# Row buffers kept from stage to stage, gsum zeroed between the loads, and the experts' shares spread by DMA through DRAM

## The chip, the cores and the metric

One core of one Trainium2 chip runs the whole program. The time is the device time of one execution in microseconds; the median of three executions is given. Five engines work side by side, each in the order of its own instructions, and meet only through semaphores: TensorE (PE; its weight loads are PEld), VectorE (DVE), ScalarE (ACT), GpSimd (POOL) and SyncE (SP), which here does nothing but issue DMAs. GpSimd issues the indirect DMAs (gathers and scatters). Work data is in SBUF (128 partitions), results of matmuls in eight PSUM banks of 128 x 512 float32.

## The reference

x has 10000 rows (nodes) of 512 float32; src and dst list 10000 edges, sorted by dst. Cut to what matters:

```python
h = layernorm(x)                                    # rows, no affine part
xn = batchnorm(h, norm1_g, norm1_b)                 # statistics over all 10000 rows
agg = segment_sum(xn[src], dst) / maximum(deg, 1)   # sum over the edges into each node
conv = relu(agg @ W_conv + b_conv)
attn = linear_attention(h, Wq, Wk, Wv, proj) @ Wo   # one graph, positions 0..63 only
z = batchnorm(conv + attn + h, norm2_g, norm2_b)    # statistics over all rows again
x1 = x + z
y = layernorm(x1)
w, chosen = top_k(y @ Wg + bg, 2); comb = onehot(chosen) * softmax(w)     # 8 shares per row
hid_e = relu(y @ W1[e] + b1[e])                     # 8 experts, 64 wide
out = x1 + sum_e comb[e] * (hid_e @ W2[e] + b2[e]) + 0.5 * (relu(y @ Ws1 + bs1) @ Ws2 + bs2)
```

Attention touches only the first 64 rows. The two batch norms need all rows before any row can go on, and this cuts the program into its stages. The kernel splits float32 factors into a high and a low part (`_high`, `_low`) and sums three matmuls in place of one.

## The kernel before, in words

`gnn_moe_kernel` (L109) runs three blocks one after another, with eight PSUM banks shared.

**`scan_and_edges` (L133).** x is read in 20 quads of 4 tiles (128 rows each) into a ring of six slots of 1 MB (L161). For each row ScalarE and VectorE form the layer norm; TensorE sums rows and squares (`add_x` L863, `add_squares` L871, some squares by POOL, L417) for the first batch norm. SP loads the quads (L311, L317) and zeroes the sums `gsum` in DRAM, 4 row tiles with each of the first `ZERO_WITH_X` = 8 quads (L263, L324) and the rest in one burst behind the last load. POOL gathers the source rows of edge tiles (L423), the first four steps' at the quads of `GATHERS_AT` (L264). Forty edge steps of 256 edges follow, the first of them begun within the scan: rows with equal destination are added by matmuls (L979), multiplied by W_conv (L997), and POOL adds them to `gsum` by an indirect DMA (`edge_step` L454, L460); it waits first for both rows_ready of the step, then for the scatters of the step before. `Wo` is loaded by SP at step 8 (L386) into the ring, which the scan has left by then, and TensorE waits for it at L1035.

**`combine_nodes` (L1076).** 20 groups of four tiles (512 rows; the last has 272 rows in three tiles) with three buffers each for `sum_in`, `x_in` and `z_rows`. SP issues for each group load_sums (L1149), load_x (L1157) and save of z to the DRAM buffer `zbuf` (L1167). VectorE takes degrees and aggregates (L1340), and combines with the bias and h to z (L1352); TensorE transposes flags (L1436), multiplies by the bias (L1446) and sums z (L1452) and its squares (L1459) for the second batch norm. The weights of the experts are loaded behind the first save. POOL builds `pick` tables (L1233 to L1241), from which VectorE makes `pick_expert` at group 15 (L1384, L1387): a matrix that copies expert shares to the 64 partitions of each expert. A tail turns the sums into `bn2_rows` (L1427).

**`experts` (L1505).** Again 20 groups, one step each. SP's step (L1603): load x two groups ahead (`rows`, four buffers), z three ahead (`z_in`, two), then store of the group before. The first loads of z and x stand ahead of the loop (L1611). POOL scales z (L1637), does the power for the layer norm (L1629) and the low half of hidden (L1651). VectorE: x + z (L1758), the shift (L1767), statistics (L1775), low parts of y (L1801), the top two (L1870 to L1895), weigh (L1855), output (L1812). ScalarE: layer norm (L1672), high parts of y (L1681), logits_T (L1706), shared relu (L1710), relu (L1697), the copy of the transposed shares (L1727), hidden_high (L1702). TensorE in one step of group i:

```python
hidden gate, chunk 0 (L1952); logits transposes (L2020); y transposes 0, 1 of i + 1 (L1943)
output(i - 1, 0), output(i - 1, 1) (L1993); comb transposes (L2028); transposes 2; chunk 1
spread(0) (L1968); output 2; transposes 3; chunk 2; spread(1); output 3; spread(2); chunk 3; spread(3)
```

`spread(c)` multiplies `pick_expert` by the eight shares of each row, so that VectorE's `weigh(c)` finds in PSUM, beside each hidden value of the chunk's two experts, its share. There is one PSUM bank for it, so spread(c + 1) waits for weigh(c). The order on VectorE of step i is: low parts 0, 1 of i + 1; x + z of i + 2; weigh(0); low 2; shift 0, 1; output 2; low 3; shift 2; statistics; weigh(1); shift 3; statistics; output 3; weigh(2); weigh(3).

Of the kernel before, what the change touches and what calls it, by code (L numbers as in the profile page):

```python
# [21 lines left out]
F32 = mybir.dt.float32  # L22
# [14 lines left out]
class Sizes:  # L37
    def __init__(self, t):
# [25 lines left out]
        assert self.D == 512 and self.E == self.N and self.M == 256 and self.DH == self.F == 64  # L64
# [44 lines left out]
def gnn_moe_kernel(nc, t, out):  # L109
    z = Sizes(t)  # L110
    gsum = nc.dram_tensor("gsum", [z.ZT * P, z.RW], F32, kind="Internal").ap()
    zbuf = nc.dram_tensor("zbuf", [z.NG * z.GN, z.D], F32, kind="Internal").ap()
    with ExitStack() as ctx:
# [9 lines left out]
        bn2_rows = sb("bn2_rows", [P, 2, z.D])  # L123
        with ExitStack() as scope:
            scan_and_edges(nc, scope, z, t, bank, ident, node_affine, attn_rows, bn1, bias_rows, gsum)
        ew = ExpertWeights(z, sb)
        with ExitStack() as scope:
            combine_nodes(nc, scope, z, t, bank, ident, node_affine, attn_rows, bias_rows, bn2_rows, ew, gsum, zbuf)
        with ExitStack() as scope:
            experts(nc, scope, z, t, bank, ident, bn2_rows, ew, zbuf, out)  # L130


def scan_and_edges(nc, scope, z, t, bank, ident, node_affine, attn_rows, bn1, bias_rows, gsum):  # L133
# [27 lines left out]
    ring = sb("ring", [P, 6 * QT * D])  # L161
# [101 lines left out]
    ZERO_WITH_X = 8  # L263
    GATHERS_AT = {13: 0, 15: 1, 17: 2, 18: 3}  # L264
# [43 lines left out]
    def _(sp):  # L308
# [549 lines left out]
    def _(pe):  # L858
# [176 lines left out]
        pe.wait_ge(wo_loaded, 16)  # L1035
# [23 lines left out]
class ExpertWeights:  # L1059
# [7 lines left out]
    def __init__(self, z, sb):  # L1067
# [7 lines left out]
        self.pick_expert = sb("pick_expert", [P, z.HC, P], F32R)  # L1075


def combine_nodes(nc, scope, z, t, bank, ident, node_affine, attn_rows, bias_rows, bn2_rows, ew, gsum, zbuf):
# [18 lines left out]
    pick = [sb(f"pick{k}", [COMB, HC, P]) for k in range(2)]  # L1097
    no_weight = sb("no_weight", [P, HC * P])
# [3 lines left out]
    x_in = sb("x_in", [P, AHEAD, GT, D])  # L1102
    z_rows = sb("z_rows", [P, AHEAD, GT, D])
# [29 lines left out]
    PE_SQUARES = sum(len(group_tiles(z, i)) - len(group_tiles(z, i)) // 2 for i in range(NG))  # L1133
    POOL_SQUARES = TILES - PE_SQUARES

    def tile_count(i, tiles):
        return GT * i + tiles
# [3 lines left out]

    def whole_tiles(i):
        return sum(n == P for n in group_tiles(z, i))
# [4 lines left out]
    def _(sp):  # L1148
        def load_sums(i):  # L1149
            tiles, s = group_tiles(z, i), i % AHEAD  # L1150
            if i >= AHEAD:
                sp.wait_ge(z_ready, tile_count(i - AHEAD, GT))
            sp.dma_start(sum_in[:, s, 0:len(tiles), :],
                         gsum[i * GN:i * GN + len(tiles) * P, :].rearrange("(t p) d -> p t d", p=P)
                         ).then_inc(sum_loaded[s], 16)

        def load_x(i):  # L1157
            whole, s = whole_tiles(i), i % AHEAD
            if i >= AHEAD:
                sp.wait_ge(h_ready, tile_count(i - AHEAD, GT))  # L1160
            sp.dma_start(x_in[:, s, 0:whole, :],
                         x[i * GN:i * GN + whole * P, :].rearrange("(t p) d -> p t d", p=P)
                         ).then_inc(x_loaded[s], 16)
            if whole < len(group_tiles(z, i)):
                sp.dma_start(x_in[0:z.REST, s, whole, :], x[i * GN + whole * P:z.N, :]).then_inc(x_loaded[s], 16)

        def save(i):  # L1167
            tiles, s = group_tiles(z, i), i % AHEAD
            sp.wait_ge(z_ready, tile_count(i, len(tiles)))
            sp.dma_start(zbuf[i * GN:i * GN + len(tiles) * P, :].rearrange("(t p) d -> p t d", p=P),  # L1170
                         z_rows[:, s, 0:len(tiles), :]).then_inc(z_saved[s], 16)
# [44 lines left out]
        for s in range(AHEAD):  # L1216
            sp.wait_ge(z_saved[s], 16 * len(range(s, NG, AHEAD)))

    @block.gpsimd
    def _(pool):  # L1220
# [12 lines left out]
        nc.gpsimd.memset(pick[0][:], 1.0)  # L1233
        po.then(nc.gpsimd.memset(pick[1][:], 1.0))
        for k in range(2):
            po.then(nc.gpsimd.affine_select(out=pick[k][:], in_=pick[k][:], compare_op=ALU.is_ge, fill=0.0,
                                            base=k * NE * F, pattern=[[P, HC], [1, P]], channel_multiplier=-F))
            last = nc.gpsimd.affine_select(out=pick[k][:], in_=pick[k][:], compare_op=ALU.is_ge, fill=0.0,
                                           base=F - 1 - k * NE * F, pattern=[[-P, HC], [-1, P]],
                                           channel_multiplier=F)  # L1240
        last.then_inc(tables, 1)  # L1241
        nc.gpsimd.memset(square_sum[:], 0.0).then_inc(pool_summed, 1)
        for i in range(NG):
            for tile, n in enumerate(group_tiles(z, i)):
                if on_pool(tile):
                    pool.wait_ge(square_ready, tile_count(i, tile + 1))
                    pool.wait_ge(pool_summed, 2 * i + tile // 2 + 1)
# [6 lines left out]
    def _(act):  # L1254
        def layernorm(i, tile):
            n, s = group_tiles(z, i)[tile], i % AHEAD
            if tile == 0:
                act.wait_ge(x_loaded[s], 16 * (i // AHEAD + 1) + (16 if i == NG - 1 else 0))
            if i > 0:
                act.wait_ge(z_ready, tile_count(i - 1, tile + 1))  # L1260
            a = GT * i + tile
            nc.scalar.activation(h[0:n, tile, :], x_in[0:n, s, tile, :], ACT.Identity,
                                 bias=node_affine[0:n, a, 1:2], scale=node_affine[0:n, a, 0:1]).then_inc(h_ready, 1)

        def transposed_flags(i):
            width = sum(group_tiles(z, i))
# [803 lines left out]
```

## Time and profile before

| | |
|---|---|
| median of 3 executions | 1376.65 us (1376.57 to 1376.93) |
| the profiled execution: its own time, its span | 1371.48 us, 1369.7 us |
| TensorE / VectorE / ScalarE / GpSimd busy | 88% / 66% / 47% / 46% |
| DMA moved | 223.54 MB, mean 163 GB/s |

```profile
PE   5978789999999957777772799999999999999998
PEclk9999899999999979999995899999999999999999
DMA  9946978878887659999945222222223332222111
GB/s 345 371 176 219 379 152 153 153 142 147 149 156 138 87 137 317 344 337 333 306 175 184 92 81 105 93 93 93 93 108 109 129 116 92 92 92 85 52 58 48
```

Each column is one fortieth of the span, 34 us. A digit is a busy share in tenths; PEclk is the granted clock of TensorE; DMA is the mean busy share of the 16 DMA engines. The scan fills the first five columns, the edge steps go on to column 15, combining covers columns 16 to 21 (DMA at 9), and the experts the rest (PE at 9).

### The profile page before, as it was taken

How to read it: one execution, taken by the hardware profiler on the slowest of the kernel's cores; microseconds unless marked ns; L12 is line 12 of the kernel's file. 1: busy time of each engine (PE TensorE's matmuls, PEld its weight loads, DVE VectorE, ACT ScalarE, POOL GpSimd, SP SyncE). 2: the span in 40 equal slices, each digit the busy share in tenths (PEclk: the TensorE clock that was granted, in tenths of full speed). 3: DMA queues.
4: the chain of work that ended last, by engine and by line, in shares of the span. 5: the costliest groups of instructions: out<-in, count | busy, mean ns of one | idle time of the engine just before them, and what ended most of it. 6: DMA issues, size and time to landing. Idle time of an engine off the chain costs nothing. (4 is left out here: it accounts for less than half of the span.)

```text
span 1369.7 us, 16655 instructions
## 1 busy us (share of the span) xinstructions
PE 1201.0 (88%) x5315; PEld 829.8 (61%) x5315; DVE 909.0 (66%) x2392; ACT 650.4 (47%) x1050; POOL 632.7 (46%) x509
## 2 busy tenths in 40 slices
PE   5978789999999957777772799999999999999998
PEld 1312478777777821121111588888888888888886
DVE  7577577767677535667656777777766677777632
ACT  3364556655556505566541444444444444444441
POOL 5798366767777432233233353333343443333321
PEclk9999899999999979999995899999999999999999
DMA  9946978878887659999945222222223332222111
GB/s 345 371 176 219 379 152 153 153 142 147 149 156 138 87 137 317 344 337 333 306 175 184 92 81 105 93 93 93 93 108 109 129 116 92 92 92 85 52 58 48
DMA packets 119391, 223.54 MB, mean 163 GB/s; under 512 B 14745, under 2 KB 19893, under 8 KB 119312
## 3 DMA queue, kind: packets, MB, share of 16 engines
q1 hardware_dynamic: 101392, 180.02, 38.0%
q0 software_dynamic: 17920, 42.61, 17.5%
q8 instruction: 33, 0.54, 0.2%
q14 instruction: 46, 0.38, 0.1%
HBM read 137.89 MB, written 84.71 MB: 163 GB/s over the span
## 5 line engine op out<-in xcount | busy, mean ns | idle before, releaser
L1651 POOL TENSOR_TENSOR hid_low<-work,hid_high 128x512 fp32r<-128x512 f32 (+1 forms) x80 | 107.9, 1348 | 365.5 <-ACT hid_high L1702 365.5
L460 POOL DMA_INDIRECT gsum<-arena,scatter_at x80 | 128.4, 1604 | 84.7 <-DMA gsum<-arena,scatter_at 52.2
L1952 PE MATMUL bank<-y_high,w_in_high 128*128 128x512 f32 (+1 forms) x400 | 160.1, 400 | 1.4 <-DVE y_low L1801 1.4
L1993 PE MATMUL bank<-w_out_high,hid_high 128*128 128x512 f32 (+1 forms) x395 | 157.5, 399 | 0.7 <-issue 0.7
L1952 PE MATMUL bank<-y_high,w_in_low 128*128 128x512 f32 (+1 forms) x400 | 156.9, 392 | 0.0
L1952 PE MATMUL bank<-y_low,w_in_high 128*128 128x512 f32 (+1 forms) x400 | 156.6, 392 | 0.0
L1452 PE MATMUL bank<-z_rows,ones 128*1 128x512 f32 (+1 forms) x158 | 84.4, 617 | 48.9 <-DVE z_rows L1352 47.2
L997 PE MATMUL bank<-w_high,sum_high 128*128 128x512 f32 x320 | 125.2, 391 | 0.6 <-DVE w_low L818 0.6
L997 PE MATMUL bank<-w_low,sum_high 128*128 128x512 f32 x320 | 125.6, 392 | 0.0
L997 PE MATMUL bank<-w_high,sum_low 128*128 128x512 f32 x320 | 125.4, 392 | 0.0
L1248 POOL TENSOR_TENSOR square_sum<-square_sum,z_square 128x512 f32<-128x512 f32 x39 | 60.2, 1543 | 140.9 <-ACT z_square L1280 140.9
L1993 PE MATMUL bank<-w_out_low,hid_high 128*128 128x512 f32 (+1 forms) x316 | 124.9, 395 | 0.0
L1993 PE MATMUL bank<-w_out_high,hid_low 128*128 128x512 f32 (+1 forms) x316 | 124.8, 395 | 0.0
L1637 POOL TENSOR_TENSOR z_in<-z_in,bn_rows 128x512 f32<-128x512 f32 (+1 forms) x79 | 108.9, 1413 | 5.7 <-DMA z_in<-zbuf 5.7
L863 PE MATMUL bank<-ring,node_affine 128*1 128x512 f32 (+1 forms) x158 | 77.5, 636 | 33.3 <-POOL node_affine L409 33.3
L1855 DVE TENSOR_TENSOR work<-work,bank 128x512 f32<-128x512 f32 (+1 forms) x80 | 53.9, 673 | 77.1 <-ACT work L1697 50.0
L979 PE MATMUL bank<-same,h_high 128*128 128x256 f32 x320 | 83.3, 296 | 23.6 <-DVE h_low L732 23.6
L1697 ACT ACTIVATE work<-bank,b_hidden 128x512 f32<-128x512 f32 (+1 forms) x80 | 53.9, 674 | 96.2 <-PE bank L1952 96.0
L1340 DVE SCALAR_TENSOR_TENSOR sum_in<-sum_in,inv_deg,bank 128x512 f32<-128x512 f32 (+1 forms) x79 | 58.2, 737 | 58.8 <-PE bank L1446 58.7
L484 ACT ACTIVATE h_square<-ring,node_affine 128x512 f32<-128x512 f32 (+1 forms) x79 | 59.4, 807 | 77.9 <-DVE node_affine L594 54.0
L1702 ACT ACTIVATE hid_high<-work 128x512 fp32r<-128x512 f32 (+1 forms) x80 | 49.8, 623 | 94.2 <-DVE work L1855 94.2
L423 POOL DMA_INDIRECT ring<-in_x,src_col x80 | 81.3, 1016 | 23.7 <-issue 22.9
(269 smaller groups left out, 2777.9 us busy)
## 6 DMA issues: line engine op xcount, KB each, us to landing
gsum<-zeros SPq DMA_DIRECT2D x20, 1056.0 KB, 14.2
sum_in<-gsum SPq DMA_DIRECT2D x19, 1056.0 KB, 7.9
ring<-in_x SPq DMA_DIRECT2D x19, 1024.0 KB, 9.6
x_in<-in_x SPq DMA_DIRECT2D x19, 1024.0 KB, 10.1
zbuf<-z_rows SPq DMA_DIRECT2D x19, 1024.0 KB, 5.5
z_in<-zbuf SPq DMA_DIRECT2D x19, 1024.0 KB, 7.6
rows<-in_x SPq DMA_DIRECT2D x19, 1024.0 KB, 5.4
out<-rows SPq DMA_DIRECT2D x19, 1024.0 KB, 4.4
```

Of the source, the lines that this page charges most:

```text
L423: nc.gpsimd.indirect_dma_start(edge_x[:, j % RING, b, :], None, x[:, :], bass.IndirectOffsetOnAxis(ap=src_col[:, 2 * j + b:2 * j + b + 1], ...
L460: nc.gpsimd.indirect_dma_start(gsum[:, :], bass.IndirectOffsetOnAxis(ap=scatter_at[:, j % 4, b:b + 1], axis=0), rows_out[:, j % 4, b, :], ...
L484: nc.scalar.activation(h_square[0:n, square_slot(J, k), :], node_x[0:n, slot[J], k, :], ACT.Square, bias=node_affine[0:n, a, 1:2], scale=n ...
L863: last = nc.tensor.matmul(x_bank[0:1, :], node_affine[0:n, a, 0:1], node_x[0:n, slot[J], k, :], start=(a == 0), stop=(a == z.FULL), skip_g ...
L979: last = nc.tensor.matmul(bank[2 * s + half][:, c % 2 * EDGES:(c % 2 + 1) * EDGES], part[:, s, a, c * P:(c + 1) * P], same[:, j % 3, a, :] ...
L997: last = nc.tensor.matmul(bank[4 + 2 * s + b][:], m[:, s, k, at], w[:, k, :], start=(k == 0 and m is sum_high and w is w_high), stop=(k == ...
L1248: nc.gpsimd.tensor_tensor(square_sum[0:n, :], square_sum[0:n, :], z_square[0:n, tile, :], ALU.add).then_inc(pool_summed, 1)
L1452: nc.tensor.matmul(x_bank[0:1, :], ones2[0:n, :], z_rows[0:n, i % AHEAD, tile, :], start=(i == 0 and tile == 0), stop=(i == NG - 1 and til ...
L1637: nc.gpsimd.tensor_tensor(z_in[0:n, s, tile, :], z_in[0:n, s, tile, :], bn2_rows[0:n, 0, :], ALU.mult).then_inc(scaled, 1)
L1651: nc.gpsimd.tensor_tensor(hid_low[:, s, c, 0:width], product[:, c % 2, 0:width], hid_high[:, s, c, 0:width], ALU.subtract).then_inc(hid_lo ...
L1952: last = nc.tensor.matmul(psum[:, 0:width], w[:, k, c * P:(c + 1) * P], m[:, s, k, 0:width], start=(k == 0 and m is y_high and w is w_in_h ...
L1993: last = nc.tensor.matmul(out_bank[tile % 2][0:n, :], m[:, s, k, at], w[:, k, :], start=(k == SH and m is hid_high), stop=(k == order[-1] ...
```

## The change

- One ring of six slots lives through all stages. `combine_nodes` has its `x_in` and `z_rows` in it, `experts` its `z_in` and `rows`. `HELD` = 2: groups are combined in the order 2, 3, ..., 19, 0, 1. The x of groups 2 and 3 (1 MB each) is loaded during the edge steps behind `Wo`, under the same semaphore; z and x of groups 0 and 1, combined last, stay in the ring, aren't saved, and `experts` begins on them without loading them. The attention rows are added at group 0, which is now at position 18; the group of three tiles stands at position 17.
- `gsum` is zeroed with 16 quads instead of 8; the first gathers move to quads 13, 14, 16, 17; TensorE adds the squares of quad 18 ahead of the sums of quad 19; `edge_step` waits for the scatters first and for each of its two row tiles by itself.
- `pick_expert`, its tables and the four `spread` matmuls go. The shares take the place behind the 32 rows of `comb_in`, so the transposes bring them to rows 32 to 39 of the PSUM bank; ScalarE copies those 8 rows first (`comb_T`) and the 32 after, in one instruction more. SP writes `comb_T` to DRAM, waits, and reads it back by two DMAs that each repeat it over 64 partitions; `weigh` reads `share` from SBUF. On VectorE weigh(0) moves behind output 2.

```diff
-    ZERO_WITH_X = 8
-    GATHERS_AT = {13: 0, 15: 1, 17: 2, 18: 3}
+    ZERO_WITH_X = 16
+    GATHERS_AT = {13: 0, 14: 1, 16: 2, 17: 3}
...
                 load_weight(wo, "Wo", wo_loaded)
+                for p in range(z.HELD):
+                    first = z.NODE_ORDER[p] * z.GN
+                    sp.dma_start(node_x[:, p + 1, :, :],
+                                 x[first:first + z.GN, :].rearrange("(k p) d -> p k d", p=P)).then_inc(wo_loaded, 16)
...
             pool.wait_ge(index_ready, j + 1)
-            pool.wait_ge(rows_ready, 2 * j + 2)
             if j > 0:
                 pool.wait_ge(scattered, 32 * j)
             for b in range(2):
+                pool.wait_ge(rows_ready, 2 * j + b + 1)
...
+            if J == QUADS - 1:
+                add_squares(J - 1)
             add_x(J)
-            add_squares(J - 1)
+            if J < QUADS - 1:
+                add_squares(J - 1)
...
-        pe.wait_ge(wo_loaded, 16)
+        pe.wait_ge(wo_loaded, 16 + 16 * z.HELD)
...
         for i in range(AHEAD):
             load_sums(i)
-            load_x(i)
+            if i >= z.HELD:
+                load_x(i)
         sp.wait_ge(e_set, 2)
         for i in range(NG):
-            save(i)
+            if i < NG - z.HELD:
+                save(i)
...
+        def spread_shares(i, s):
+
+            width = sum(group_tiles(z, i))
+            sp.wait_ge(comb_ready, i + 1)
+            sp.dma_start(shares[s, :, 0:width], comb_T[:, 0:width]).then_inc(share_saved, 16)
+
+            wait_unless_first(sp, product_ready, HC * i)
+            sp.wait_ge(share_saved, 16 * i + 16)
+            for e in range(2):
+                sp.dma_start(share[e * HALF:(e + 1) * HALF, :, 0:width],
+                             shares[s].rearrange("(c e) n -> e c n", e=2)[e, :, 0:width].partition_broadcast(HALF)
+                             ).then_inc(share_loaded, 16)
...
                 load_z(i + 3, (r + 1) % 2)
+            spread_shares(i, r % 2)
             if not isinstance(i, int) or i > 0:
                 store(i - 1, (r - 1) % 4)
 
-        load_z(0, 0)
-        load_x(0, 0)
-        load_z(1, 1)
-        load_x(1, 1)
         load_z(2, 0)
...
             act.wait_ge(comb_transposed, i + 1)
-            nc.scalar.activation(hid_low[0:COMB, s, SH, 0:width], gate_bank[0:COMB, 0:width], ACT.Copy
+            wait_unless_first(act, share_saved, 16 * i)
+            nc.scalar.activation(comb_T[:, 0:width], gate_bank[EXACT:EXACT + NE, 0:width], ACT.Copy
                                  ).then_inc(comb_ready, 1)
+            nc.scalar.activation(hid_low[0:COMB, s, SH, 0:width], gate_bank[0:COMB, 0:width], ACT.Copy)
...
                 dve.wait_ge(relu_ready, HC * i + c + 1)
-                dve.wait_ge(weights_spread, HC * i + c + 1)
+                dve.wait_ge(share_loaded, 32 * i + 32)
...
-                                        spread_bank[:, 0:width], ALU.mult).then_inc(product_ready, 1)
+                                        share[:, c, 0:width], ALU.mult).then_inc(product_ready, 1)
...
-            weigh(0)
             lows(2)
             if two_more:
                 add_shift(i + 2, later, 0)
                 add_shift(i + 2, later, 1)
             output(i - 1, (r - 1) % 4, 2)
+            weigh(0)
             lows(3)
...
             expert_chunk(i, s, 1)
-            spread(i, s, 0)
             output(i - 1, 1 - s, 2)
             transposes(3)
             expert_chunk(i, s, 2)
-            spread(i, s, 1)
             output(i - 1, 1 - s, 3)
-            spread(i, s, 2)
             expert_chunk(i, s, 3)
-            spread(i, s, 3)
```

## Rows read from the trace of the kernel before

In the windows the columns are: the stretch, its us, the busy us (and instructions) of PE, PEld, DVE, ACT and POOL, the granted clock, the DMA share and GB/s. In the timelines: start us, us busy, engine, line, operation, out<-in, count, and in brackets the idle time before and what ended it.

**Rows 1.** The trace's windows, 560 to 660 us (combining) and 760 to 1340 us (experts).
```profile
560.00:660.00 100.00, 77.22 (x209) 18.16 (x206) 72.07 (x138) 66.12 (x104) 31.53 (x22) 1.00 0.99 341
...
760.00:1340.00 580.00, 572.47 (x2693) 465.42 (x2694) 400.56 (x1082) 253.22 (x417) 218.88 (x164) 0.99 0.25 91
```

**Rows 2.** The chain of waits through one expert step: start us, us, what.
```profile
1010.27 0.44 PE bank L2028 x4
...
1013.93 0.23 PE bank L1968
...
1014.16 3.25 PE bank L1993 x14
...
1032.94 0.34 PE bank L2020 x4
...
1040.83 0.44 PE bank L2028 x4
```

**Rows 3.** Timeline of ScalarE in that step.
```profile
1010.74 0.59 ACT L1727 ACTIVATE hid_low<-bank 32x512 fp32r<-32x512 f32 x1 [4.56 <-PE bank L2028]
...
1028.85 0.63 ACT L1702 ACTIVATE hid_high<-work 128x512 fp32r<-128x512 f32 x1 [0.75 <-DVE work L1855]
...
1030.90 0.69 ACT L1710 ACTIVATE shared_relu<-bank,b_hidden 64x512 f32<-64x512 f32 x1
```

**Rows 4.** Timeline of VectorE and GpSimd in that step.
```profile
1014.35 0.69 DVE L1855 TENSOR_TENSOR work<-work,bank 128x512 f32<-128x512 f32 x1 [0.95 <-PE bank L1968]
...
1015.56 2.39 DVE L1767 TENSOR_TENSOR rows<-rows,bn_rows 128x512 f32<-128x512 f32 x2
...
1018.51 0.69 DVE L1801 TENSOR_TENSOR y_low<-bank,y_high 128x512 fp32r<-128x512 f32 x1
...
1024.76 0.68 DVE L1855 TENSOR_TENSOR work<-work,bank 128x512 f32<-128x512 f32 x1
...
1015.78 1.62 POOL L1651 TENSOR_TENSOR hid_low<-work,hid_high 128x512 fp32r<-128x512 f32 x1 [10.01 <-ACT hid_high L1702]
```

**Rows 5.** DMA issues: transfer, queue, kind, count, KB each, median us to landing.
```profile
sum_in<-gsum SPq DMA_DIRECT2D x19, 1056.0 KB, 7.9
...
rows<-in_x SPq DMA_DIRECT2D x19, 1024.0 KB, 5.4
...
rows<-in_x SPq DMA_DIRECT2D x1, 512.0 KB, 3.3
...
out<-rows SPq DMA_DIRECT2D x1, 32.0 KB, 2.6
```

**Rows 6.** Timelines of GpSimd and VectorE where the experts' stage starts.
```profile
727.25 5.37 POOL L1637 TENSOR_TENSOR z_in<-z_in,bn_rows 128x512 f32<-128x512 f32 x4 [5.67 <-DMA z_in<-zbuf]
...
729.80 3.36 DVE L1758 TENSOR_TENSOR rows<-rows,z_in 128x512 f32<-128x512 f32 x2 [8.60 <-DMA rows<-in_x]
```

**Rows 7.** Timelines of ScalarE and TensorE in the experts' step 0.
```profile
767.36 0.59 ACT L1727 ACTIVATE hid_low<-bank 32x512 fp32r<-32x512 f32 x1 [2.34 <-PE bank L2028]
...
779.22 0.50 PE L1968 MATMUL bank<-hid_low,pick_expert 128*128 128x512 f32 x1 [3.29 <-DVE work L1855]
...
788.34 0.41 PE L2020 MATMUL bank<-ident,logits_T 8*128 8x8 f32 x4
```

**Rows 8.** Waits from 560 to 660 us, and SyncE's saves of two groups (timeline).
```profile
DVE sum_in L1340 <- PE bank L1446: 27.4, 10, 2.7
...
606.93 0.38 SPq L1170 DMA_DIRECT2D zbuf<-z_rows  x1
...
616.30 0.38 SPq L1170 DMA_DIRECT2D zbuf<-z_rows  x1
```

**Rows 9.** Timelines of TensorE, SyncE and GpSimd, end of scan and first scatter.
```profile
144.13 1.88 PE L871 MATMUL bank<-h_square,ones 128*1 128x512 f32 x4
...
127.81 30.89 SPq L324 DMA_DIRECT2D gsum<-zeros  x13
...
168.99 1.64 POOL L460 DMA_INDIRECT gsum<-arena,scatter_at  x1 [0.98 <-DMA gsum<-zeros]
```

More of the change, by code:

```diff
@@ L63, in __init__ @@
         self.LAST_T = -(-self.LAST // P)
-        assert self.D == 512 and self.E == self.N and self.M == 256 and self.DH == self.F == 64
+        self.HELD = 2
+        self.NODE_ORDER = [(p + self.HELD) % self.NG for p in range(self.NG)]
+        assert self.QT == self.GT and self.D == 512 and self.E == self.N and self.M == 256 and self.DH == self.F == 64
         assert self.STEPS % 2 == 0 and self.NG % 2 == 0 and self.NE == 8
@@ L1232, in _ @@
                                 base=-3 * NE, pattern=[[0, 1]], channel_multiplier=1).then_inc(tables, 1)
[L1233 to L1241, printed above, removed]
         nc.gpsimd.memset(square_sum[:], 0.0).then_inc(pool_summed, 1)
         for i in range(NG):
-            for tile, n in enumerate(group_tiles(z, i)):
+            for tile, n in enumerate(tiles_of(i)):
                 if on_pool(tile):
                     pool.wait_ge(square_ready, tile_count(i, tile + 1))
-                    pool.wait_ge(pool_summed, 2 * i + tile // 2 + 1)
+                    pool.wait_ge(pool_summed, squares_until(i, tile, True) + 1)
                     nc.gpsimd.tensor_tensor(square_sum[0:n, :], square_sum[0:n, :], z_square[0:n, tile, :],
@@ L1299, in _ @@
         for i in range(NG):
-            tiles = group_tiles(z, i)
+            tiles = tiles_of(i)
             for tile in range(len(tiles)):
                 layernorm(i, tile)
-                if tile == GT - 1 and i + 1 < NG:
+                if tile == len(tiles) - 1 and i + 1 < NG:
                     transposed_flags(i + 1)
@@ L1469, in _ @@
                     flag_transposes(i + 1)
-                if i + 1 < NG and tile == GT - 1:
-                    for ahead in range(len(group_tiles(z, i + 1))):
+                if i + 1 < NG and tile == len(tiles) - 1:
+                    for ahead in range(len(tiles_of(i + 1))):
                         bias(i + 1, ahead)
@@ L1475, in _ @@
                     add_square(i, tile - 1)
-        add_square(NG - 1, len(tiles) - 1)
+            if not on_pool(len(tiles) - 1):
+                add_square(i, len(tiles) - 1)
         pe.wait_ge(pool_summed, POOL_SQUARES + 1)
@@ L1502, in in_fours, with experts @@
         step(i, i % 4)
-def experts(nc, scope, z, t, bank, ident, bn2_rows, ew, zbuf, out):
+def experts(nc, scope, z, t, bank, ident, bn2_rows, ring, ew, zbuf, shares, out):
     def sb(name, shape, dt=F32):
@@ L1521, in experts @@
     zero3 = sb("zero3", [HALF, D])
-    z_in = sb("z_in", [P, 2, GT, D])
-    rows = sb("rows", [P, 4, GT, D])
+    slots = ring[:].rearrange("p (s k d) -> p s k d", s=6, k=GT)
+    z_in = slots[:, 3:5]
+    rows = [slots[:, k] for k in (1, 2, 5, 0)]
+    assert z.HELD == 2
     work = sb("work", [P, (HC + 2) * GN])
@@ L1579, in load_x @@
             wait_unless_first(sp, saved[r], 4 * (i - r))
[L1580 removed]
+            sp.dma_start(rows[r][:, 0:whole, :],
                          x[bass.ds(i * GN, whole * P), :].rearrange("(t p) d -> p t d", p=P)
@@ L1960, in expert_chunk @@
             hidden(i, s, c, hid_bank[c % 2], hidden_done)
-        def spread(i, s, c):
-            width = sum(group_tiles(z, i))
-            if c == 0:
-                pe.wait_ge(comb_ready, i + 1)
-            wait_unless_first(pe, product_ready, HC * i + c)
-            nc.tensor.matmul(spread_bank[:, 0:width], pick_expert[:, c, :], hid_low[:, s, SH, 0:width],
-                             start=True, stop=True).then_inc(weights_spread, 1)
         def output(i, s, tile):
```

156 lines of the change are left out of this document (83 added, 73 removed).

## The prediction

> **What bounds the kernel now.** I read the header and the busy shares of the page first, then the stages in the table of windows, then the chain of waits, the timelines of the engines beside it, and the DMA issues last. The windows show two regimes. While nodes are combined the DMA engines are busy 0.99 of the time and TensorE is not; in the experts' stage TensorE is busy 572 of 580 us and the DMA engines 0.25 [rows 1]. The chain through one expert step is TensorE alone, matmul after matmul: from one transpose of the shares to the next are 1040.83 − 1010.27 = 30.56 us, and a `spread` matmul holds 0.23 of them [rows 2]. So in this stage, 42% of the time, TensorE's instruction count sets the pace, as long as what ScalarE and VectorE hand it is early.
>
> **Experts, steady steps.** Four spreads go: 4 × 0.23 = 0.92 us of every step, and TensorE alone would need 30.56 − 0.92 = 29.64. But the first weighing now waits for a round trip that did not exist: ScalarE's copy of the shares (0.59, at 1010.74 [rows 3]), a write of 16 KB to DRAM, two reads of 512 KB each, issued by SP one after the other. The trace has no such transfers; the nearest rows are these [rows 5]. Write, W: the 32 KB store took 2.6 us; I take 1.8 as it is half as large, with bounds 1.2 and 2.6. Reads, R: 512 KB in one piece took 3.3, 1 MB took 5.4 (two issues make 1 MB); I take 5.2, with bounds 3.3 and 7.9 (the row that has the DMA engines crowded). At a DMA share of 0.25 there is room. SP waits in spread_shares ahead of the store of the group before; that store's data is ready only with output 3, just before weigh(2), 14 us after the copy [rows 3, 4], and the loads are two or three steps ahead, so nobody waits for SP.
>
> First weighing: d = 0.59 + 1.8 + 5.2 = 7.6 us after the copy starts, against 14.35 − 10.74 = 3.61 now [rows 3, 4]. Whether that matters is a second loop, of VectorE and ScalarE, that TensorE hides today. After weigh(0), hidden_high(0) takes its 0.6 and y_high(3) another 0.6, each with its handover 0.7, so low(3) is 1.96 after weigh(0) starts. From low(3) to weigh(2) VectorE works without a gap: 24.76 − 18.51 = 6.25 [rows 4]. From weigh(2), ScalarE runs hidden_high(2), two layer norms, relu(3) and hidden_high(3), which ends 28.85 + 0.63 − 24.76 = 4.72 later, then logits_T and the shared relu of 0.69 each: 6.09 [rows 3, 4]. The logits transpose (L2020) can't start earlier, and from it to the next copy on ScalarE are 1040.83 + 0.47 − 1032.94 = 8.36 [rows 2, 3], TensorE's own work. The loop is d + 1.96 + 6.25 + 6.09 + 8.36 = d + 22.66. Today it is 26.3 and has over 4 us to spare; with d = 7.6 it is 30.26. The change also orders weigh(0) behind output(2), which can't start before TensorE's tile at 1014.16 + 3.25 − 0.23 = 1017.18, so d is at least 1017.18 + 0.68 − 1010.74 = 7.1 whatever the DMAs do: the loop is never under 29.8.
>
> One more cost: weigh now reads both operands from SBUF. When VectorE's two adds of two SBUF operands met POOL's hid_low they took 2.39 us instead of 2 × 0.68 [rows 4]. Weigh(2), or an add before it, will meet POOL now and then. I charge 0.4 a step, less than the 1.0 of that meeting; bounds 0 and 1.6 (a whole hid_low). Together P = 30.66, 0.1 over today's 30.56; over some 17 periods +1.7 us. Bounds of W and R alone: d from 7.1 to 11.1, P from 29.8 to 34.2, −13 to +62; the upper end needs the crowded row, and the value taken is the quiet ones'.
>
> The Trainium skill ("SBUF — State Buffer", "SBUF: two separate sides") says that a VectorE instruction with two SBUF inputs and a GpSimd one that reads SBUF take a shared port pair in turns, the later blocked in full. The row of 2.39 us agrees. By this rule the 0.4 is right; without it P would be 30.26 and the whole sum 7 us lower. Another page ("DMA: Bandwidth & Descriptors", "Anatomy of one DMA — SWDGE (gpsimd) path") fits 2.0 us plus bytes/436e3 to one DMA: an estimate of 2.0 + 4.4 for the round trip, so that output(2) and not the DMA would release weigh(0), and the sum would be about 8 us lower. It measured another queue, and the row of 1 MB at 5.4 here is above its 4.4.
>
> **Experts, start.** Groups 0 and 1 stay in the ring, so POOL's first scale need not wait for the z load: it started at 727.25 after 5.67 us of idling for the z load, so it could at 721.6 [rows 6]. VectorE's first add waited until 729.80 for x, the later of the two loads [rows 6]; now it follows POOL's first tile at about 723. From there both did the same work back to back, but they meet: POOL's four tiles, 5.37 us, end at 727, where before they ended at 732.6, after 2.8 us of overlap. So of 6.8 I take 6.5; bounds 5 and 7.5. The loads that leave cost nothing more.
>
> **Experts, step 0.** No output matmuls fill this step. The copy starts at 767.36, weigh(0) 7.6 later at 774.96, and by the loop's 1.96 + 6.25 + 6.09 the logits transpose is at 789.26; now it is at 788.34 [rows 7]. +0.9, bounds −3.3 (TensorE's stall of 3.29 before the spread at 779.22 [rows 7] gone) and +4. **Last step** (272 rows): spreads go, 4 × 0.12, the weighings come 7.6 after the copy; hidden_high(3) lands within a few tenths of today. 0, bounds −0.7 and +2.
>
> **Combine.** No engine waits for a load there; VectorE waits for the bias matmul [rows 8], inside a ring TensorE, ScalarE, TensorE, VectorE that repeats each 616.30 − 606.93 = 9.4 us, as SP's saves show [rows 8]. So 4.2 MB less (two loads, two saves) on busy DMA engines is worth nothing. What goes is pick_expert's two VectorE instructions, once, at most 0.7 each by VectorE's instructions of that shape [rows 4], and four POOL selects ahead of its squares: −1; bounds −3 and +1. If the transfers set the pace after all, it is a rival.
>
> **Scan and edges.** Squares of quad 18, 1.88 us [rows 9], move from behind the last sums to the time when TensorE waits for the last node_affine: −1.5. Zeroing was one burst of 30.89 us behind the scan's loads, and the first scatter waited for it till 168.99 [rows 9]; half of it now lies between the loads. It ends earlier, but the scan's loads share the DMA engines with 8.4 MB more. I give the earlier scatters 2.5, a guess well under the burst's length since POOL and TensorE have the rest of the scan to finish first, and the scan's delay 0. Two more MB beside Wo, which TensorE waits for once, take 2.1 MB / 341 GB/s = 6 us of a shared bus [rows 1]; I charge 2. Sum −2, bounds −6 and +4.
>
> **Sum.** −2 − 1 − 6.5 + 0.9 + 1.7 + 0 = −6.9. Against the profiled 1371.48 us this is 1364.6; the median of the runs shown, 1376.65, is 5.2 above the profiled time, so 1369.8.
>
> **Rivals.** A, the second loop never binds: d 7.1 and slack that I don't see. P is 29.64, step 0's stall goes: −2 − 1 − 6.5 − 3.3 − 17 × 0.92 = −28.4, so 1348. For: 30.26 − 29.64 is only 0.6 in a loop of fifteen handovers. Against: output(2) alone brings it to 29.8. B, combine is paced by bytes: 4.2 MB / 0.341 = 12.3 us instead of 1 [rows 1], so 1358.5. For: the share of 0.99. Against: no engine waits on a load. C, slower: the round trip puts weigh(0) so late that every step pays. The other terms give −8.6; that is used up at P = 30.56 + 8.6/17 = 31.07, so at d = 8.0 and W + R = 7.4, only 0.4 over what I take. At W + R = 8.0, P is 31.65, +18.5 over 17 steps, and the kernel takes 1386.6; with the crowded row 7.9 for R beyond 1400. For: three transfers with two waits on one queue, an unmeasured write. Against: quiet DMA engines. D, it does not do what it says: the held rows save nothing as POOL or TensorE is held by something else at the start; +6.5 on my sum, 1376.
>
> **How the numbers follow.** Forecast 0.45 (own range 1360 to 1377, by P from 30.2 to 31.0 and the edge term), A 0.18, B 0.1, C 0.19, D 0.08. The range goes from 1347, which takes in A, to 1388, which cuts off half of C. A change of 0.2%, 2.75 us, is about what can be told from none. Faster: most of the forecast (0.36), A, B: 0.64. Within: 0.08 of the forecast, D's 0.06, a little of C: 0.15. Slower: 0.21.
>
> **What would show it.** The period of L2028 (29.6: A; 30.7: mine; over 31.1: C). VectorE's idle time ahead of weigh(0): put down to share's DMA if the round trip decides, to L1993's output(2) if not; gaps of TensorE ahead of the logits transpose with ScalarE's logits_T as releaser show the second loop. Issue-to-landing of the share write and reads gives W and R. POOL's first scale right behind its memset shows the start; nine tenths of DMA share and 9.4 us per group show combine unchanged, 8 or less show B. I am wrong if weigh(0) comes within 7 us of the copy and the period is still over 30.2, or if the scan ends later than before.

## The result and the profile after

The kernel after takes 1425.47 us (median of 4 executions, 1423.14 to 1427.07), the kernel before 1376.61 (1376.0 to 1376.93): the ratio is 1.0357, 95% interval 1.0337 to 1.0376. It is 49 us slower where I forecast 7 faster, and above the range. The profiled execution took 1423.14 us, its span is 1421.4.

From the page of the kernel after, TensorE's line of the 40 slices, the chain that ended last, and the row of weigh:

```profile
PE   5979899999999866777827899899999999999998
...
PE 15%; DVE 11%; DMA 11%; ACT 7%; issue 3%; SPq 1%; POOL 0%; DVEq 0%; ACTq 0%; POOLq 0%
PE bank L2022 12%; DMA share<-shares 9%; DVE work L1893 3%; DVE ln_stats L1813 3%; DVE ring L1805 2%; ACT y L1707 2%; DMA shares<-of_expert 2%; PE bank L1981 2%; ACT hid_high L1737 1%; PE bank L1990 1%; ACT shared_relu L1745 1%; ACT work L1732 1%; ACT y_high L1716 1%; ACT of_expert L1741 1%; ACT of_expert L1763 1%
...
L1893 DVE TENSOR_TENSOR work<-work,share 128x512 f32<-128x512 f32 (+1 forms) x80 | 54.6, 685 | 104.3 <-DMA share<-shares 55.4
```

The same line of the kernel before:

```profile
PE 43%; DVE 2%; DMA 1%; issue 0%; ACT 0%; POOL 0%; SPq 0%; DVEq 0%
```

There the chain, as far as it can be followed back, was TensorE and nearly nothing else. Now it passes through five hands, and the read of the shares alone holds 9% of the span. The coarse slices hardly show it: TensorE still has eights and nines. The row of weigh does: VectorE idles 104.3 us ahead of it, and 55.4 of them end with the DMA.

The chain of waits through one expert step of the kernel after, from one copy of the shares (L1763) to the next (start us, us, what). It answers to [rows 2]:

```profile
1002.91 0.58 SPq L1628
1003.54 6.70 DMA share<-shares
1010.36 0.70 DVE work L1893
1011.62 0.59 ACT y_high L1716
1012.84 0.80 DVE ring L1805
1013.64 1.20 DVE ln_stats L1813 x2
...
1018.42 0.69 DVE work L1893
1019.67 1.51 ACT y L1707 x2
...
1021.78 0.70 DVE work L1893
...
1024.56 0.38 PE bank L2049 x4
1024.94 1.10 PE bank L1981 x8
1026.04 7.93 PE bank L2022 x28
1033.96 0.45 PE bank L2057 x4
1034.52 0.60 ACT of_expert L1763
1035.13 1.47 DMA shares<-of_expert
```

This is the second loop of the prediction, in its order: read, weigh(0), y_high(3), low(3) and its followers, weigh(2), layer norms, relu, weigh(3), logits, and only then TensorE. The copy before this one began at 1000.82, so the period is 1034.52 − 1000.82 = 33.70 us where it was 30.56 [rows 2]. Over the 17 steady steps (all but the first and the short last) the mean is 33.55.

Two rows from the timelines of the kernel after: ScalarE's copy that begins the step, and TensorE's logits transposes behind their idle time.

```profile
1000.82 0.59 ACT L1763 ACTIVATE of_expert<-bank 8x512 f32<-8x512 f32 x1 [5.41 <-PE bank L2057]
...
1024.56 0.38 PE L2049 MATMUL bank<-ident,of_expert 8*128 8x8 f32 x4 [2.61 <-ACT shared_relu L1745]
```

| piece of the loop, us | predicted | measured |
|---|---|---|
| copy begins to weigh(0) begins (d) | 7.6 | 1010.36 − 1000.82 = 9.54 |
| weigh(0) to low(3) | 1.96 | 1.87 |
| low(3) to weigh(2) | 6.25 | 6.19 |
| weigh(2) to the logits transposes | 6.09 | 6.14 |
| logits transposes to the next copy | 8.36 | 1034.52 − 1024.56 = 9.96 |
| meeting GpSimd on VectorE | 0.4 | not seen |
| period | 30.66 | 33.70 |

Three of the five pieces are right within 0.1. Two are 1.9 and 1.6 short in this step, and these are the loss. Of d, the write took 1.47 us (1.8 taken) and the reads from the first issue 0.58 + 0.04 + 6.70 = 7.3 us (5.2 taken).

### The profile page after: what moved, and what is told of

Its sections match the earlier page's. It is cut to its first block and busy times, and to the rows that moved or that the text cites. A ratio compares the mean times of both kernels' runs of the same rounds, so it can differ in the third digit from the quotient of the medians.

```text
span 1421.4 us, 16575 instructions
## 1 busy us (share of the span) xinstructions
PE 1210.2 (85%) x5235; PEld 836.7 (59%) x5235; DVE 901.4 (63%) x2389; ACT 653.9 (46%) x1070; POOL 623.4 (44%) x503
## 5 line engine op out<-in xcount | busy, mean ns | idle before, releaser
L1686 POOL TENSOR_TENSOR hid_low<-work,hid_high 128x512 fp32r<-128x512 f32 (+1 forms) x80 | 100.8, 1261 | 428.9 <-ACT hid_high L1737 428.9
L2022 PE MATMUL bank<-w_out_high,hid_high 128*128 128x512 f32 (+1 forms) x395 | 166.8, 422 | 1.0 <-issue 1.0
L2022 PE MATMUL bank<-w_out_low,hid_high 128*128 128x512 f32 (+1 forms) x316 | 129.6, 410 | 0.0
L2022 PE MATMUL bank<-w_out_high,hid_low 128*128 128x512 f32 (+1 forms) x316 | 127.9, 405 | 0.0
L1471 PE MATMUL bank<-ring,ones 128*1 128x512 f32 (+1 forms) x158 | 85.7, 627 | 47.6 <-DVE ring L1375 47.6
L1893 DVE TENSOR_TENSOR work<-work,share 128x512 f32<-128x512 f32 (+1 forms) x80 | 54.6, 685 | 104.3 <-DMA share<-shares 55.4
L1672 POOL TENSOR_TENSOR ring<-ring,bn_rows 128x512 f32<-128x512 f32 (+1 forms) x79 | 109.2, 1412 | 0.1
L1850 DVE TENSOR_TENSOR ring<-ring,bank 128x512 f32<-128x512 f32 (+1 forms) x79 | 54.0, 683 | 64.9 <-PE bank L2022 64.9
L2022 PEld LDWEIGHTS bank<-w_out_high,hid_high 128*128 128x128 f32 (+1 forms) x395 | 79.8, 202 | 19.2 <-issue 1.2
```

Source lines behind the costliest of these rows:

```text
L1471: nc.tensor.matmul(x_bank[0:1, :], ones2[0:n, :], z_rows[i % AHEAD][0:n, tile, :], start=(i == 0 and tile == 0), stop=(i == NG - 1 and til ...
L1672: nc.gpsimd.tensor_tensor(z_in[0:n, s, tile, :], z_in[0:n, s, tile, :], bn2_rows[0:n, 0, :], ALU.mult).then_inc(scaled, 1)
L1686: nc.gpsimd.tensor_tensor(hid_low[:, s, c, 0:width], product[:, c % 2, 0:width], hid_high[:, s, c, 0:width], ALU.subtract).then_inc(hid_lo ...
L1893: nc.vector.tensor_tensor(product[:, c % 2, 0:width], relu_out[:, c, 0:width], share[:, c, 0:width], ALU.mult).then_inc(product_ready, 1)
L2022: last = nc.tensor.matmul(out_bank[tile % 2][0:n, :], m[:, s, k, at], w[:, k, :], start=(k == SH and m is hid_high), stop=(k == order[-1] ...
```

## The experiments

Copies of the shares mark the steps, so (last − first) / 19 of their row is the mean period of a kernel, the short last one included. Each row is from its kernel's groups by shape: line, operation, count, shortest, median and longest ns, first and last start. The kernel before:

```profile
L1727 ACT ACTIVATE hid_low<-bank x20: 387/587/588, 767.4 to 1343.1; 32x512 fp32r<-32x512 f32 x19, 32x272 fp32r<-32x272 f32 x1
```

The kernel after:

```profile
L1763 ACT ACTIVATE of_expert<-bank x20: 390/590/591, 763.1 to 1395.2; 8x512 f32<-8x512 f32 x19, 8x272 f32<-8x272 f32 x1
```

e1, with the matmuls back:

```profile
L1763 ACT ACTIVATE hid_low<-bank x20: 387/587/588, 764.7 to 1337.9; 32x512 fp32r<-32x512 f32 x19, 32x272 fp32r<-32x272 f32 x1
```

e3, with one trip:

```profile
L1764 ACT ACTIVATE of_expert<-bank x20: 391/591/591, 762.4 to 1325.4; 8x512 f32<-8x512 f32 x19, 8x272 f32<-8x272 f32 x1
```

e5, read in pairs:

```profile
L1764 ACT ACTIVATE of_expert<-bank x20: 387/587/591, 767.6 to 1327.1; 8x512 f32<-8x512 f32 x19, 8x272 f32<-8x272 f32 x1
```

e7, with filler:

```profile
L1763 ACT ACTIVATE of_expert<-bank x20: 390/591/592, 769.1 to 1380.5; 8x512 f32<-8x512 f32 x19, 8x272 f32<-8x272 f32 x1
```

Mean periods: before 30.30, after 33.27, e1 30.17, e3 29.63, e5 29.45, e7 32.18. Between before and after, 19 × 2.97 = 56 us. The profiled executions differ by 52; the rest, 4 us, was won ahead of the experts' loop (its first copy comes at 763.1 and not at 767.4). The medians differ by 49.

**e1, the spread matmuls back.**

```diff
-            spread_shares(i, r % 2)
...
-                dve.wait_ge(share_loaded, 32 * i + 32)
+                dve.wait_ge(weights_spread, HC * i + c + 1)
...
             expert_chunk(i, s, 1)
+            spread(i, s, 0)
```

> The kernel after with the four spread matmuls, the pick tables and weigh(0) in their old places; the shared ring, the held groups, their order and the zeroing stay as changed. Theory (the share's round trip makes a loop of VectorE and ScalarE that sets the period): the period of an expert step falls from 33.70 us to before's 30.56, and what is left of the change is edges -2.0, combining +3.5, start of the experts -5.8, so about 1376.6 - 4 = 1372. Rival (the shared ring, the held groups or the traffic they move slow the experts): the period stays over 32 and the time over 1400.

Measured: 1366.12 us, ratio 0.993 (0.9909 to 0.9951), period 30.17. The share's trip, not the ring or the traffic, slows the steps. The rest of the change gives 10 us by itself, more than the 4 that I added up from single profiles; some 3 of them are steady steps of 30.37 where before has 30.57, which no run explains.

**e2, the shares alone on the kernel before.** The diff of the change's last part, on separate buffers.

> The kernel before with only the experts' shares changed: matmuls and pick_expert out, the round trip through DRAM in, weigh(0) behind output 2. Theory: period 33.7 us against 30.56, 18 to 19 steps, so +56 to +60 and about 1433 to 1436. Rival (the ring slows the experts): close to 1377 and a period near 30.

Measured: 1435.11 us, ratio 1.0434 (1.04 to 1.0467), mean period 33.44. The two halves of the change add up: 1.0434 × 0.993 = 1.036, and the whole is 1.0357.

**e3, one trip.**

```diff
-            spread_shares(i, r % 2)
+            if isinstance(i, int) and i == 0:
+                spread_shares(i, r % 2)
...
-                dve.wait_ge(share_loaded, 32 * i + 32)
+                dve.wait_ge(share_loaded, 32)
```

> The kernel after with the round trip made in step 0 alone; later steps weigh with step 0's shares, so no step but the first waits for one. It leaves out the shares of groups 1 to 19. Weigh still reads two operands from SBUF and still stands behind output 2. Theory: weigh(0) is released by output 2, about 7 us after the copy, the loop is 29.8 and TensorE's own sum 29.64, so the period is 29.7 to 30.2, TensorE stops idling and its clock stays up: about 1425.5 - 18.5 x 3.7 = 1357 (1352 to 1364). Rival (it is the SBUF operands of weigh meeting GpSimd, not the trip): the period stays over 32, time over 1395.

Measured: 1355.42 us, ratio 0.9849 (0.9826 to 0.9872), period 29.63. Weigh still reads both operands from SBUF and nothing is lost by it. In its step at 1004.54 the next transposes of the shares come at 1034.04, 29.50 later, 0.14 under TensorE's own 29.64 of the prediction, and its chain is TensorE alone. That the mean period comes out at 29.63 is chance: it holds a first step of 36.2, with the one trip in it, and the short last of 25.65.

**e4, the read in four chunks.**

```diff
-            for e in range(2):
-                sp.dma_start(share[e * HALF:(e + 1) * HALF, :, 0:width],
-                             shares[s].rearrange("(c e) n -> e c n", e=2)[e, :, 0:width].partition_broadcast(HALF)
-                             ).then_inc(share_loaded, 16)
+            for c in range(HC):
+                sp.dma_start(share[:, c, 0:width],
+                             shares[s, 2 * c:2 * c + 2, 0:width].unsqueeze(1).broadcast_to([2, HALF, width])
+                             ).then_inc(share_loaded[c], 16)
```

> The kernel after with the share read back by four DMAs, one per chunk of hidden (128 partitions x 2 KB, 256 KB each), each with a semaphore of its own, so that weigh(0) waits for a quarter of the bytes. Theory: read time to the first chunk falls from 6.9 to about 3 us, weigh(0) is then released by output 2, period 29.7 to 30.3, time 1357 to 1365. Rival (the read's time is a fixed latency and not its bytes, or four issues on SP delay it): the first chunk lands hardly earlier, period above 32.5, time over 1400.

Measured: 1536.66 us, ratio 1.1155 (1.1126 to 1.1184). Not lower but 111 us above the kernel after. VectorE's timeline in e4 shows the four weighings of a step:

```profile
1012.42 0.69 DVE L1893 TENSOR_TENSOR work<-work,share 128x512 f32<-128x512 f32 x1 [2.77 <-DMA share<-shares]
...
1017.60 0.69 DVE L1893 TENSOR_TENSOR work<-work,share 128x512 f32<-128x512 f32 x1 [0.70 <-issue]
...
1022.80 0.69 DVE L1893 TENSOR_TENSOR work<-work,share 128x512 f32<-128x512 f32 x1 [1.44 <-issue]
...
1028.02 0.69 DVE L1893 TENSOR_TENSOR work<-work,share 128x512 f32<-128x512 f32 x1 [4.45 <-issue]
```

Each comes 5.2 us after the other, though only the first is put down to the DMA. I read them as landing with their chunks: 256 KB in 5.2 us is 50 GB/s. The window of e4 while it reads (columns as in [rows 1]):

```profile
1005.00:1020.00 15.00, 15.00 (x69) 12.23 (x68) 8.38 (x14) 3.02 (x5) 2.26 (x2) 1.00 0.12 45
```

The window of the kernel after while it reads:

```profile
1003.00:1010.00 7.00, 7.00 (x34) 5.75 (x34) 2.89 (x5) 0.69 (x1) 0.00 (x0) 1.00 0.66 150
```

A DMA share of 0.12 is that of two busy engines of sixteen; the reads of the kernel after keep 0.66 of them busy. My DMA has the two experts as outermost dimension, that of the kernel after 64 partitions. The rule of the Trainium skill ("DMA: Bandwidth & Descriptors", "Why a DMA increments its semaphore by 16 and not by 1") is that the number of engines is the largest up to 16 that divides the slowest dimension of both sides; with a 2 there it gives two engines, and the 0.12 agrees. Neither theory was tested by e4: it changed the shape of the read as well as the size of its parts.

**e5, the read in eight pairs.**

```diff
+            for c in range(HC):
+                for e in range(2):
+                    sp.dma_start(share[e * HALF:(e + 1) * HALF, c, 0:width],
+                                 shares[s, 2 * c + e, 0:width].partition_broadcast(HALF)
+                                 ).then_inc(share_loaded[c], 16)
...
+                dve.wait_ge(share_loaded[c], 32 * i + 32)
```

> As e4, but each chunk is read by two DMAs whose outermost dimension is 64 partitions and not the two experts (eight DMAs of 128 KB a step, two per chunk). In e4 the chunks landed 5.2 us apart, 256 KB each, 50 GB/s. Theory (e4's outermost dimension of two left most DMA engines out, and the bytes set the read time): the first pair lands some 3 us after its issue, weigh(0) about 5.5 to 6 us after the copy's start by the DMAs, so output 2 releases it; period 29.6 to 30.3, time 1355 to 1366. Rival (a small read from one place in DRAM is slow however it is cut, or eight issues on SP take too long): first chunk over 5 us after its issue, period over 32, time over 1395.

Measured: 1353.24 us, ratio 0.9823 (0.9785 to 0.9862), period 29.45. It beats both kernels, with the same bytes over the same DRAM buffer. The row of its DMA issues:

```profile
share<-shares SPq DMA_DIRECT2D x152, 128.0 KB, 3.1
```

That of the kernel after:

```profile
share<-shares SPq DMA_DIRECT2D x38, 512.0 KB, 6.0
```

Weigh(0) needs a quarter of the bytes and gets them in 3.1 us instead of 6.0 to 7; the later chunks land under work that VectorE has anyway. The whole megabyte takes about as long as before: in the step of e5 whose copy begins at 1006.40 the eight reads are issued from 1008.50 on and the last bytes move at about 1015.3, 6.8 us later. The gain is that the first quarter comes early, not that the read is faster. Weigh(0) then starts 6.96 us after the copy, behind output 2, as in e3 (7.02). The chain of e5 over one step is TensorE's:

```profile
1019.16 8.40 PE bank L1991 x36
...
1028.99 6.39 PE bank L2023 x28
1035.38 0.44 PE bank L2058 x4
```

**e6, e5 with weigh(0) in its old place, and e8, the kernel after with the same edit.**

```diff
-            weigh(0)
             lows(3)
...
                     add_z(i + 2, later, tile)
+            weigh(0)
             lows(2)
```

> As e5, with weigh(0) back ahead of low 2, its place before the change. Theory: weigh(0) now waits for the DMA pair alone, low 2, two shifts and output 2 queue behind it on VectorE; if the pair comes 5.5 us after the copy, all of them are about 2 us later than before; the loop would still be under TensorE's 29.6, so the time is within 4 us of e5. Rival (the queueing behind a waiting weigh(0) matters): 3 us or more slower than e5.

> The kernel after with only weigh(0) back ahead of low 2. Theory: the DMA releases weigh(0) as before, but low 2, two shifts and output 2 (0.6 each, 2.5 in all) now queue behind it, and low 3 with them: 2.4 us more a step, period about 36, time about 1468. Rival (the new place of weigh(0) is itself part of the loss): faster than 1425.

Measured: e6 1370.1 us, ratio 0.9952 (0.9933 to 0.9971), 17 us slower than e5. e8 1485.13, ratio 1.0798 (1.0759 to 1.0838), 60 slower than the kernel after. Both are slower than expected (within 4 us of e5, and 1468). The move behind output 2 is a gain, and a large one with a late share. In e6 I had left out that the second loop grows by what queues behind the waiting weigh(0). Its chain from the copy on shows it:

```profile
1007.10 0.60 ACT of_expert L1764
1007.72 1.48 DMA shares<-of_expert
1009.21 0.47 SPq L1629
1009.73 3.25 DMA share<-shares
...
1014.38 2.30 DVE ring L1806 x2
...
1017.20 0.68 DVE y_low L1840
```

Two adds take 2.30 us there and not 1.3, as they meet GpSimd's hid_low, and low(3) is 4.1 us after weigh(0) instead of 1.87. In e8 the clock adds to it: from the logits transposes to the next copy the granted clock is 0.71 to 0.83 in the steady steps and the stretch 9.8 to 11.4 us.

**e7, filler on TensorE.**

```diff
+            for k in range(11):
+                nc.tensor.matmul(bank[7][:, 0:width], w_in_high[:, 0, 0:P], y_high[:, s, 0, 0:width],
+                                 start=(k == 0), stop=(k == 10))
             in_register(pe, i + 1)
             pe.wait_ge(consts3, 1)
             pe.wait_ge(logits_ready, i + 1)
```

> The kernel after with eleven matmuls of 512 columns added on TensorE, to a bank nobody reads, just ahead of the logits transposes, where it idles 2.6 us a step. They add work and no result. In the kernel after the stretch from the logits transposes to the next copy of the shares took 9.96 us against 8.36 before, with a granted clock of 0.83. Theory (TensorE's clock falls because it idles): the stretch returns to 8.4 to 8.6 and the period from 33.7 to 32.1 to 32.4, time about 1396 to 1402. Rival (the stretch is longer for another reason, or the filler delays the transposes): period 33.7 or more, time 1425 or more.

Measured: 1405.82 us, ratio 1.0198 (1.0153 to 1.0243), period 32.18, as expected, and the time 4 us above the range given. 220 useless matmuls make the kernel 20 us faster. The window of ten us from the logits transposes on, in the kernel after:

```profile
1024.50:1034.50 10.00, 9.94 (x47) 8.35 (x48) 8.07 (x31) 4.37 (x8) 5.44 (x4) 0.83 0.58 208
```

The same in e7:

```profile
1021.90:1031.90 10.00, 9.98 (x55) 8.52 (x56) 8.57 (x32) 5.92 (x11) 5.48 (x4) 1.00 0.60 209
```

The granted clock is 0.83 behind the idle 2.61 us and 1.00 behind the filler. In the chains the 28 output matmuls take 7.93 us in the kernel after, 6.40 in e7, and in e7 the stretch from the logits transposes to the copy is 1030.29 − 1021.92 = 8.37:

```profile
1021.92 0.38 PE bank L2053 x4
...
1023.33 6.40 PE bank L2022 x28
...
1030.29 0.60 ACT of_expert L1763
```

Step by step the kernel after is less even than its one chain suggests. In 14 of its 17 steady steps the stretch takes 9.9 to 10.0 us at 0.83. In three (the fourth, eleventh and seventeenth step) it takes 8.2 to 8.3 at 1.00, though VectorE and ScalarE hand over as late as in the others; what decides it no run shows. In e7 all 17 have 8.2 to 8.4 at 1.00. The mean steady step falls from 33.55 to 32.32, 21 us over 17 steps, and the mean d stays at 9.7 to 9.8: the filler changes the clock and not the loop.

**e9 to e12, the parts ahead of the loop, in one series.** e9 is e5 again. e10 is e5 with

```diff
-    ZERO_WITH_X = 16
+    ZERO_WITH_X = 8
```

and the old gathers and last squares. e11 is e5 with every group saved, and z and x of groups 0 and 1 loaded in front of the experts' loop. e12 is e2 with the reads of e5.

> e5 once more, as the measure for the three that follow: 1353 within 4 us.

> e5 with the zeroing, the places of the first gathers and the order of TensorE's last squares as before the change. Theory (they are worth the 2.0 us by which combining began earlier in the profile): 2 us slower than e9. Rival (lost in the spread of the front part, or slower for the loads sharing with zeroing): within 1 us of it, or faster.

> e5, but all groups are saved to DRAM and z and x of groups 0 and 1 are loaded again where the experts' stage starts, as before the change; groups are still combined in the changed order. Theory (in the profile GpSimd's first scale began 5.8 us sooner behind its memset): 5 to 7 us slower than e9. Rival (the start is held by something else): within 1.5 us.

> The kernel before with the shares alone changed, read in pairs as in e5, weigh(0) behind output 2: no shared ring, no held groups, old zeroing. Theory (a round trip short enough for TensorE to set the period, 29.5 us instead of 30.3 by the copies of the shares, 19 periods): 15 us faster than before, 1361, and 8 slower than e9, of which holding gives 4 to 6 and zeroing 2. Rival (the gain of e5 comes from the ring as much as from the matmuls): under 6 us faster than before.

Measured, before 1373.41 in this series: e9 1348.68, ratio 0.9812 (0.9792 to 0.9833); e10 1353.35, 0.9852 (0.9832 to 0.9872); e11 1352.02, 0.9845 (0.9826 to 0.9864); e12 1353.06, 0.9857 (0.9834 to 0.9879). The zeroing, with the moved gathers and squares, gives 4.7 us (2 expected) and the loads spared 3.3 (5 to 7 expected), each with intervals that just touch or overlap: the sign is likely, the sizes are not fixed. e12 is the surprise: 20 us faster than before by the shares alone, only 4.4 behind e9 where the parts of e10 and e11 sum to 8. The profiles say what is given back. From SP's first load of sums to VectorE's copy of bn_rows, combining took 216.6, 217.4 and 215.8 us in the kernels before, e12 and e2, which combine in the order 0 to 19, and 218.6 to 222.5 in the eleven kernels with groups 0 and 1 last. The new combining costs 3.3 us in the mean; these eleven also share the ring and have x of groups 2 and 3 loaded early, so it need not be the order alone. The start after it, from bn_rows to the first copy of the shares, is 47.3 to 47.4 in before, e2, e12 and e11, and 41.7 in the other ten: 5.7 won. Net of the 3.3, holding the groups is worth about 2 by the profiles; by the medians of e9 and e11 it is worth nothing.

The first scale of GpSimd in the kernel after, against [rows 6]:

```profile
722.99 0.10 POOL L1658 MEMSET neg_half<- 128x4 f32 x1 [5.00 <-POOLq L132]
723.17 5.82 POOL L1672 TENSOR_TENSOR ring<-ring,bn_rows 128x512 f32<-128x512 f32 x4
```

## Why the prediction was wrong, step by step

**Steady steps: the mechanism right, two terms short.** The sign turned here. The loop d + 22.66 was right as a form, in the order of its pieces and in three of their lengths. The rival C stood beside the forecast with its break-even, W + R = 7.4; W + R came out at 1.47 + 7.3 = 8.8. The term that failed is R, the reads. I took 5.2 from the 5.4 us of a 1 MB load in one DMA, and the reads took 7.3 from the first issue; I gave nothing for the second issue or for another kind of read. The crowded row, 7.9 [rows 5], was the nearer one, though nothing else crowded the DMA engines: from 1004.3 to 1009.5 the reads kept them busy 0.89 of the time at 200 GB/s, where combining has 341 GB/s at 0.99 [rows 1]. So most of the excess lies in moving the bytes. Whether it comes from 64 partitions to a DMA or from all of them reading the same few KB, no run took apart. In the step shown d is 1.9 too long, in the mean of the 17 steps 2.1 (9.72), × 17 = 36.

**TensorE's clock: a term that was missing.** The piece from the logits transposes to the next copy was called TensorE's own work and taken at 8.36. That holds only while TensorE has no gap. In the kernel after TensorE idles 2.6 us ahead of the transposes, and then works at a granted clock of 0.83 over ten us: 9.96 instead of 8.36, 1.6 us in 14 of the 17 steps and nothing in three, 22 in all. e7 shows it by removing it: 8.37, and 21 us over the 17 steps. So the loss of a loop that binds is not its excess alone, and rival C was priced too low: at W + R = 8.8 its sum gives 1400, and the kernel took 1425. How short a gap already costs clock no run shows.

**Operands in SBUF: a rival term that was not there.** I charged 0.4 a step for weigh's two SBUF operands. Weigh lasts 0.67 us in the mean before, 0.69 after and 0.67 in e3, in which all eighty weighings read two SBUF operands and the steady step is 29.5. The cover is the order: in the step of the kernel after shown above, GpSimd's four hid_low start at 1011.79, 1016.17, 1019.84 and 1023.22 and take 1.3 each, and the weighings, at 1010.36, 1014.76, 1018.42 and 1021.78, fall between them. The rule of the shared port pair that the prediction names from the Trainium skill ("SBUF — State Buffer", "SBUF: two separate sides") is borne out in other places, by the two adds of 2.30 us in e6 as by [rows 4]; the weighings don't meet a hid_low.

**Rival A's price was the right one for a short trip.** e3 and e5 have steady steps of 29.5, where A named 29.64. My floor for d, 7.1 by output(2), was right (7.02 in e3), but the loop is not bound to 29.8 by it: in e3 its pieces are 7.02, 1.87, 6.21, 6.15 and 8.24, together 29.49, as long as TensorE's own. There is next to no slack left: the shared relu ends at 1026.12 in e3, and TensorE takes up the logits at 1026.27.

**Start of the experts: right in the profiles.** 6.5 predicted, 5.7 in every profile with held groups (41.7 against 47.3). The medians of e9 and e11 show 3.3 of it.

**Step 0: too low.** +0.9 predicted; weigh(0) came 773.09 − 763.10 = 9.99 us after the copy, by the same read, and the logits transposes 25.2 us after it where they were 21.0: +4.2. From there to the next copy it is 10.7 us and not 8.4, at a granted clock of 0.75, so the whole first step is 6.5 longer.

**Combine: the wrong sign.** −1 predicted, +3.5 in the profile of the kernel after (220.18 against 216.63). I counted transfers and pick_expert, and not that another order of groups has a price. Bytes were no bound, as I argued, and rival B is out: the period of a group stayed 9.4 to 9.6 in the run of the groups. The price lies in the two groups combined last. From the first load of sums to the save of the group at position 17 are 192.1 us before and 192.6 after; behind it VectorE's longest wait for the bias matmul, before and after, is

```profile
703.29 0.75 DVE L1340 SCALAR_TENSOR_TENSOR sum_in<-sum_in,inv_deg,bank 128x512 f32<-128x512 f32 x1 [2.69 <-PE bank L1446]
...
703.82 0.75 DVE L1363 SCALAR_TENSOR_TENSOR sum_in<-sum_in,inv_deg,bank 128x512 f32<-128x512 f32 x1 [5.11 <-PE bank L1465]
```

What in those two groups costs it stays open. At position 18 the attention rows are added behind the group of three tiles, and the last group now has four tiles to drain; from 692 to 704 us TensorE's granted clock is 0.72 where it was 1.00 before, but before it dipped to 0.78 in the 16 us after that. No run took these apart.

**Scan and edges: the size open.** −2 predicted, and SP's first load of combining moved by 503.29 − 501.26 = 2.0. That agreement is chance. In eight profiles of kernels with the same front (after, e3 to e9) this first load lies anywhere from 499.6 to 508.8, and the first copy of the shares from 760.3 to 769.1, so one profile can't tell 2 us here. e9 against e10 says 4.7, with intervals that touch.

In sum, from the profiled executions, 1371.48 and 1423.14 us:

| term, us | predicted | measured |
|---|---|---|
| scan and edges | −2 | −2.0, by chance |
| combining | −1 | +3.5 |
| start of the experts | −6.5 | −5.8 |
| first step | +0.9 | +6.5 |
| 17 steady steps | +1.7 | +50.7 |
| last step and end | 0 | −1.2 |
| sum | −6.9 | +51.7 |

## What to carry to other kernels

Before a resource that costs little on the busy engine is replaced by a round trip, write out the loop of the other engines through that trip, in order, and its slack: here 4 us of slack were hidden behind TensorE, and four matmuls of 0.23 us bought 5.9 us of latency. If the trip is late, make its first piece small with a semaphore of its own, keep the waiting instruction behind everything that can run without it, and don't leave a small dimension outermost in the DMA, as the two experts were in e4 (0.12 of the DMA engines busy against 0.66). And when TensorE begins to wait, add to the wait what its clock then costs.

## What the runs showed of the hardware that I had not expected

- A DMA with two in its outermost dimension ran at 45 to 50 GB/s with a DMA share of 0.12; the same bytes with 64 there at 150 GB/s and 0.66.
- Eleven added matmuls a step in a 2.6 us gap of TensorE brought its granted clock from 0.83 to 1.00 in the ten us that follow, and the kernel from 1425 to 1406 us. Without them three steps of 17 had 1.00 all the same.
- Two reads that each repeat a few KB of DRAM over 64 partitions kept the DMA engines 0.89 busy at 200 GB/s; combining reached 341 GB/s at 0.99.
